# First layer of a two-layer gated cross-attention kernel: three probability buffers, a longer lead of scores over PV, more masks laid by ScalarE

## The diff under test

PT gets a third buffer. ST and the exponential are issued two tiles ahead of PV instead of one, a seed three tiles ahead, and the maxima of the next group must be closed three tiles ahead of its first tile. The planner's condition for a seed is looser by 0.7 us, and the plan then has 235 seeded tiles. To make room in the on-chip memory, the output weight WoX and the dense weight Wd share one buffer: each is loaded again in every batch, in steps of their own (wo_in, wd_in), behind the last reader of the other.

```diff
     def seed(self, m):
-        if self.act + self.SCALAR["seed"] <= self.pe + .25:
+        if self.act + self.SCALAR["seed"] <= self.pe + .25 + 0.7:
...
-            put(46, ("rest",))
+            put(46, ("rest",), ("wo_in", 0))
         else:
             put(8, ("Y", b - 1, 0))
             put(12, ("Y", b - 1, 1))
-            put(13, ("var", b - 1, 1), ("root", b - 1, 1))
-            put(14, ("xn", b - 1, 1))
+            put(13, ("wd_in", b - 1))
+            put(15, ("var", b - 1, 1), ("root", b - 1, 1))
+            put(17, ("xn", b - 1, 1))
...
             put(32, ("F", b - 1, 1))
+            put(34, ("wo_in", b))
...
-            if m + 1 < B * tiles and (m + 1) % NT == 0:
-                while o.closed < (m + 1) // NT + 1:
+            if m + 3 < B * tiles and (m + 3) % NT == 0:
+                while o.closed < (m + 3) // NT + 1:
                     o.piece(late=True)
             if t == 0 and G >= 1:
                 o.other(("copyout", G - 1))
             slot(0)
-            if m + 1 < B * tiles:
-                o.other(("ST", m + 1, 0))
+            if m + 2 < B * tiles:
+                o.other(("ST", m + 2, 0))
             slot(1)
-            if m + 1 < B * tiles:
-                o.other(("ST", m + 1, 1))
-                if m + 2 < B * tiles:
-                    o.seed(m + 2)
-                o.other(("exp", m + 1))
+            if m + 2 < B * tiles:
+                o.other(("ST", m + 2, 1))
+                if m + 3 < B * tiles:
+                    o.seed(m + 3)
+                o.other(("exp", m + 2))
             slot(2)
             o.other(("PV", m))
...
         o.item(("Y", b, 1))
+        o.other(("wd_in", b))
...
-    for step in (("ST", 0, 0), ("ST", 0, 1), ("exp", 0)):
-        o.other(step)
+    for m in range(2):
+        for step in (("ST", m, 0), ("ST", m, 1), ("exp", m)):
+            o.other(step)
...
-        PT = sb("PT", [P, 2, HQ], F32, mA)
+        PT = sb("PT", [P, 3, HQ], F32, mA)
...
-        Wd = sb("Wd", [P, KC, D], F32, mA)
+        Wd = WoX
...
+                elif kind == "wo_in":
+                    b = step[1]
+                    if b:
+                        sp.wait_ge(ring_ready, made["F", b - 1, QT - 1])
                     for j in range(J):
                         for r in range(2):
...
-                                         ).then_inc(loaded_rest, 16)
-                    sp.dma_start(Wd[:], dense.rearrange("(c p) n -> p c n", p=P)).then_inc(loaded_rest, 16)
+                                         ).then_inc(loaded_wo, 16)
+                elif kind == "wd_in":
+                    sp.wait_ge(ring_ready, made["Y", step[1], QT - 1])
+                    sp.dma_start(Wd[:], dense.rearrange("(c p) n -> p c n", p=P)).then_inc(loaded_wd, 16)
...
-                        te.wait_ge(loaded_rest, 16 * (3 * B + 2 * J + 1))
+                        te.wait_ge(loaded_rest, 16 * 3 * B)
+                        te.wait_ge(loaded_wo, 16 * 2 * J * (b + 1))
...
+                    if first:
+                        te.wait_ge(loaded_wd, 16 * (b + 1))
...
-                                       PT[0:w, m % 2, j * Q:(j + 1) * Q], start=(t == 0), stop=(t == NT0 - 1))
+                                       PT[0:w, m % 3, j * Q:(j + 1) * Q], start=(t == 0), stop=(t == NT0 - 1))
...
-                    if m >= 2:
-                        ae.wait_ge(pv_done, m - 1)
-                    ae.activation(PT[0:w, m % 2, :], PS[0:w, 2 + 2 * (m % 2):4 + 2 * (m % 2), :].rearrange("p a n -> p (a n)"),
+                    if m >= 3:
+                        ae.wait_ge(pv_done, m - 2)
+                    ae.activation(PT[0:w, m % 3, :], PS[0:w, 2 + 2 * (m % 2):4 + 2 * (m % 2), :].rearrange("p a n -> p (a n)"),
                                   ACT.Exp, scale=D0 ** -0.5).then_inc(exp_done, 1)
```

More of the change, by code:

```diff
@@ L742, in flamingo_kernel @@
         gate_made = sem("gate_made")
+        loaded_wo = sem("loaded_wo")
+        loaded_wd = sem("loaded_wd")
         x_done = sem("x_done")
```

## The program it belongs to

```python
x = x + tanh(g_xattn[0]) * _L0_xattn_ref(_layernorm(x), ctx, ctx, w_q, w_k, w_v, w_out, mask)
x = x + tanh(g_ffn[0]) * _L0_ffn_ref(_layernorm(x), gate, kernel, bias, lora_A, lora_B, ...)
# _L0_xattn_ref
scores = einsum('bghnd,bgsd->bghns', query, key) / D_HEAD ** 0.5
scores = where(mask, scores, finfo(scores.dtype).min)
attention = softmax(scores, axis=-1)
out = einsum('bghns,bgsd->bghnd', attention, value)
return out.transpose(0, 3, 1, 2, 4).reshape(b, n, D_MODEL) @ w_out.T
# _L0_ffn_ref
base_out = matmul(x, kernel) + bias      # plus two low-rank products
```

## Where the time went without the edit

| | before |
|---|---|
| median of 3 runs | 2480.72 us (2473.38 to 2484.31) |
| profiled execution | 2460.51 us, span 2458.7 us |
| granted TensorE clock, mean | 0.972 |
| TensorE matmul busy | 2359.2 us (96%) |
| VectorE busy | 1570.6 us (64%) |
| ScalarE busy | 1298.3 us (53%) |
| GpSimd busy | 160.5 us (7%) |

### Its profile

How to read it: one execution, slowest core, us unless ns; L and a number is a source line. 1 busy time by engine, 2 the same in 40 slices (tenths; PEclk the granted TensorE clock), 3 DMA queues, 4 the chain that set the end, 5 groups by cost and what they waited for, 6 DMA issues and landing times.

```text
span 2458.7 us, 36616 instructions
## 1 busy us (share of the span) xinstructions
PE 2359.2 (96%) x13312; PEld 1510.4 (61%) x13312; DVE 1570.6 (64%) x3617; ACT 1298.3 (53%) x1636; POOL 160.5 (7%) x158
## 2 busy tenths in 40 slices
PE   7889999899999999999999999999999999999998
PEld 4234443344334533338999777777777777777775
DVE  6555576667666776843454666666676776666664
ACT  1455456555565565662323555555565645555553
POOL 3000000000000023400000000000000000000000
PEclk8889999999999999999999999999999999999998
DMA  5221130004000124504776423333332322233211
GB/s 171 42 81 32 26 96 1 1 11 102 9 1 4 39 63 144 193 1 165 245 246 222 132 66 92 92 92 92 101 91 68 88 63 80 81 92 92 75 26 35
DMA packets 135445, 206.36 MB, mean 84 GB/s; under 512 B 68694, under 2 KB 109150, under 8 KB 131426
## 3 DMA queue, kind: packets, MB, share of 16 engines
q1 hardware_dynamic: 133682, 194.19, 27.5%
q0 software_dynamic: 1584, 9.84, 1.2%
HBM read 133.56 MB, written 54.03 MB: 76 GB/s over the span
## 4 chain that ended last, share of the span: by engine, by line
PE 73%; DVE 4%; ACT 2%; issue 2%; DMA 1%; SPq 0%; DVEq 0%; ACTq 0%
PE PS L1229 9%; PE PS L1376 6%; PE PS L1443 5%; PE PS L1288 5%; PE PS L1494 4%; PE PS L1495 4%; PE PS L1496 4%; PE PS L1524 4%; PE PS L1515 4%; PE PS L1516 4%; PE PS L1360 4%; PE PS L1361 3%; PE PS L1451 1%; PE PS L1459 1%; PE PS L1461 1%
## 5 line engine op out<-in xcount | busy, mean ns | idle before, releaser
L1749 DVE CUSTOM_DVE_ANT_0 junk<-PS,mq 128x400 bf16<-128x400 f32 (+1 forms) x1024 | 558.2, 573 | 246.0 <-PE PS L1288 239.7
L1608 ACT ACTIVATE PT<-PS 128x1024 f32<-128x1024 f32 (+1 forms) x416 | 425.2, 1024 | 369.2 <-PE PS L1361 300.7
L1648 ACT ACTIVATE PT<-PS 128x512 f32<-128x512 f32 (+1 forms) x480 | 285.4, 597 | 388.6 <-PE PS L1496 380.6
L1844 DVE TENSOR_REDUCE pm<-PS 128x1 f32<-128x466 f32 x512 | 316.4, 637 | 69.4 <-PE PS L1443 65.1
L1288 PE MATMUL PS<-KX,QX 96*128 96x400 bf16 (+1 forms) x1024 | 334.1, 346 | 14.3 <-DVE RC L1773 8.6
L1869 DVE TENSOR_TENSOR PL<-PT,PH 128x1024 fp32r<-128x1024 f32 (+1 forms) x240 | 293.5, 1223 | 61.1 <-ACT PH L1656 60.8
L1376 PE MATMUL PS<-PT,VX 128*32 128x256 f32 (+1 forms) x3328 | 272.7, 400 | 18.3 <-ACT OS L1624 11.1
L1656 ACT CAST PH<-PT 128x1024 fp32r<-128x1024 f32 (+1 forms) x240 | 251.9, 1049 | 7.7
L1360 PE MATMUL PS<-QX,KX 98*128 98x512 bf16 (+1 forms) x600 | 235.3, 392 | 15.3 <-DMA QX<-NMT 15.3
L1288 PEld LDWEIGHTS PS<-KX,QX 96*128 96x128 bf16 x1024 | 94.6, 98 | 230.6 <-issue 118.3
L1361 PE MATMUL PS<-mT,identb 128*128 128x512 bf16 (+1 forms) x600 | 234.4, 391 | 0.0
(11 more groups left out here) (201 smaller groups left out, 3686.1 us busy)
## 6 DMA issues: line engine op xcount, KB each, us to landing
VD<-KO SPq DMA_DIRECT2D x48, 384.0 KB, 3.1
KD<-KO SPq DMA_DIRECT2D x36, 384.0 KB, 2.7
WqH<-WQD SPq DMA_DIRECT2D x16, 768.0 KB, 4.3
WqL<-WQD SPq DMA_DIRECT2D x16, 768.0 KB, 5.9
WoH<-WOD SPq DMA_DIRECT2D x16, 768.0 KB, 5.4
WoL<-WOD SPq DMA_DIRECT2D x16, 768.0 KB, 8.0
KX<-KS SPq DMA_DIRECT2D x192, 50.0 KB, 2.2
C<-in_ctxT POOLq DMA_DIRECT2D x3, 3202.0 KB, 14.5
```

What stands on the lines that cost most here:

```text
L1608: ae.activation(PT[0:w, m % 2, :], PS[0:w, 2 + 2 * (m % 2):4 + 2 * (m % 2), :].rearrange("p a n -> p (a n)"), ACT.Exp, scale=D0 ** -0.5).t ...
L1749: ve.tensor_tensor_reduce(junk[:, bank_of[step], 0:w], PS[:, bank(step), 0:w], mq[:, row % QT, s:s + w], 1.0, MASKED, ALU.add, ALU.max, pm ...
L1844: ve.tensor_reduce(pm[:, row, c:c + 1], PS[:, bank1(step), 0:CH1[c][1]], AX.X, ALU.max).then_inc(freed1[bank1(step)], 1)
```

## On the chip

The edit cost 0.64% of the run time.

| | before | after |
|---|---|---|
| median | 2473.38 us (11 runs, 2459.08 to 2484.31) | 2488.16 us (11 runs, 2483.23 to 2495.68) |
| profiled execution | 2460.51 us, span 2458.7 us | 2486.33 us, span 2484.4 us |
| granted TensorE clock, mean | 0.972 | 0.961 |
| matmul busy | 2359.2 us | 2329.4 us |
| ScalarE busy | 1298.3 us | 1411.4 us |

The ratio is 1.0064, with a 95% interval of 1.0043 to 1.0085: slower by 0.6%, where 2428 us was forecast. The profiled execution of before is near the fast end of its runs, so the two traces differ by 25.7 us where the medians differ by 14.8. Each later kernel was timed beside the kernel before anew, whose median was then 2475.7 or 2476.7 us; so differences between kernels that were not timed together carry a shift of some 3 us.

What follows compares the result with a forecast made beforehand. TensorE was taken as the limit in the first layer's attention, roughly 100 to 1130 us. Terms: -52 - 15 + 8 + 5 + 2 = -52 us, giving 2428 us, range 2400 to 2456.

Steps and rivals of the forecast that it cites:

- 52 us saved by 119 masks that ScalarE lays: First layer's attention: 119 more tiles get their mask from ScalarE, each saving TensorE about 0.435 us, 52 us in all.
- 15 us of waits won: TensorE's waits on the maxima's transfer (15 us) and the exponentials (7 us): 15 us back of these 22.
- 15 us lost elsewhere: Allowances: 8 us for new waits on seeds and output copy, 5 us for VectorE, 2 us for the dense weight.
- the forecast price: Two mask matmuls on TensorE, each 0.22 us before its successor: about 0.435 us saved per tile laid by ScalarE.
- the term for the maxima: Group maxima closed a tile before needed: should hide most of the 15 us TensorE waits behind their transfer.
- The rival named, ScalarE as the limit at 2500 us,: TensorE waits 0.6 us per added cast, 71 us against 52, about 2500 us; slower by over 0.5% given 0.04.
- The wait for the output copy: TensorE's 11 us wait for the output copy stays; the copy queues behind more ScalarE work, within an 8 us allowance.
- VectorE, given 5 us,: VectorE must deliver the same score maxima in less time with an earlier deadline; may take 5 us.
- The dense weight: Dense weight now loads inside the tail, with some 13 us to land; 2 us allowed.

## Afterwards

### Why the prediction was wrong

The forecast was 2428 us: 52 us saved by 119 masks that ScalarE lays, and nothing net from the rest, 15 us of waits won and 15 us lost elsewhere. Measured were 2488.2 against 2473.4 us.

**The main cause.** TensorE was given less to do, but more than the gain was spent on waiting for the row maxima, because the change took away the lead with which they used to arrive. TensorE's idle time in the first layer's attention rose from 47 to 104 us, and its mean clock there fell from about 0.98 to 0.95. That stretch, from the first copy of a group's output to the last, grew by 27 us: -52 us of masks at the forecast price, +57 us of idle time, and +22 us that are left and put down to the lower clock. In the ten stretches of 100 us from 100 to 1100 us the granted clocks lack 0.27 in sum before and 0.51 after, which is 54 and 102 us at 1.2 GHz; 48 us more at half speed cost up to 24.

Where the time went, from the first copy of a group's output to that of the 24th group, which ends the third batch, and from there to the last copy (us, idle time of TensorE, mean granted clock):

| kernel | first three batches: time, idle, clock | last batch: time, idle, clock |
|---|---|---|
| before | 787.5, 41, 0.97 | 215.3, 7, 0.99 |
| the change | 775.3, 57, 0.96 | 253.5, 47, 0.91 |
| the change with the old seed condition (121 masks on ScalarE) | 755.9, 23, 0.99 | 229.2, 19, 0.95 |
| the change with both repairs (230 masks on ScalarE; told below) | 757.5, 51, 0.98 | 209.9, 14, 1.00 |

So the change was 12 us ahead of before at the end of the third batch, and lost 38 us in the last. There the maxima had been written 7 to 11 tiles ahead, and there alone SyncE also moves the second layer's weights. Four waits for maxima make 33 of the 47 us of idle time, the longest 21.3 us.

**The step that failed** is the term for the maxima: "closing the maxima a tile before they are needed should hide most of the 15 us", with 5 us for VectorE. Measured: TensorE's waits on the maxima's transfer rose from 17 to 49 us instead of falling (waits that name no releaser counted in), and those at the closing transpose, on VectorE's row maximum, from 1.5 to 17.9. The step took the new deadline for an improvement on what was there. But after the first batch the deadline was not what placed the maxima before: the plan had run up to 11 tiles ahead of it.

The planner lays a score piece early only if, by its own costs, VectorE has emptied a PSUM bank, and the transpose that closes a group's maxima only if VectorE is idle. It charges VectorE 0.66 us a piece, 21.1 us for the 32 of a group. On TensorE a group of 13 tiles at the end of a batch fell from between 25.4 and 26.6 us to 23.5. By the planner's reckoning, VectorE then has hardly time to spare beside its other work, and the maxima came at the deadline, two tiles ahead, almost throughout. On the chip VectorE did not hold the score pieces up: they start 0.50 us apart when they stand in a row, 16 us a group, and in the changed kernel VectorE sat idle for 282 us waiting for them (217 before). It was the order laid down in advance that gave the lead away, on a cost a third too high. The planner with 0.50 us in place of 0.66 would give 220 masks to ScalarE and have the maxima 8 to 29 tiles ahead from the eighth group on; that is worked out from the plan and was not run.

Three measurements hold this up. With the seed condition put back and all other parts of the change kept, the kernel took 2449.6 us, 1.2% faster than before: in the changed kernel the 114 extra masks cost 39 us rather than saving 50, and the rest of the change (third buffer, longer lead, earlier deadline, shared weight buffer) was worth 26 us, where the sum had put it at nothing net. With the looser condition alone in the kernel before, without the longer lead, it took 2576.5 us, 4.0% slower, with the maxima mostly one tile ahead. And with the extra masks kept but the maxima closed without waiting for an idle VectorE (3 to 5 tiles ahead), it took 2461.7 us, 26 us less than the change.

**What the lost slack met.** In the last batch SyncE also loads and stores the second layer's weights, in order with the maxima. One store step waited for GpSimd until 10.5 us after the maxima were ready, and its 3 MB went ahead of them: TensorE stood for 21.3 us. Later it stood for 8.7 us behind 2.5 MB of loads. Before, maxima written some ten tiles ahead passed the same steps without one wait of TensorE on them in the last batch. The prediction did not look at what else stood in that queue. With these transfers issued by GpSimd instead, the changed kernel took 2461.8 us, 26 us less, nearly all of it in the last batch (253.5 to 228.5 us). Spreading the steps on SyncE gave 16 us only, since TensorE still waited 9.4 and 8.0 us for maxima behind loads.

**With both repairs**, the weight transfers on GpSimd and the transpose not held back, the kernel took 2424.5 us, 2.2% faster than before, and its TensorE busy time was 49.6 us lower, which bears out the 0.435 us a tile. That the gain of 52 us equals the forecast is luck. Some 26 us of it came with the rest of the change, before any extra mask, and 25 us with the extra masks and the two repairs together, while the kernel with few masks still waited 16.6 us for maxima in SyncE's queue. Over the first three batches the repaired kernel with 230 masks on ScalarE is no faster than the unrepaired one with 121 (757.5 and 755.9 us): its busy time there is 26 us lower and its idle time 28 us higher, 20 of them at the closing transposes. So what was lost between the change and this kernel is shown; what the extra masks are worth end to end, once nothing delays the maxima, is not, since both repairs were never run with few masks.

**The rival named, ScalarE as the limit at 2500 us,** was the wrong one. The time came near, but TensorE waited 13 us for exponentials and laid masks in after, against 7 before, with ScalarE busy for 68% of the stretch (59% before). **The wait for the output copy** was put at 11 us and more; it fell to 4.4. **VectorE**, given 5 us, is told above: the wait is at the transpose. **The dense weight** loaded in the tail, put at 2 us, cost nothing that can be seen: from the last output copy to the end it is 1351 us before and 1350 after.

**Still open.** The waits on the row maximum at the closing transpose are 18 us after the change and 29 us in the best kernel. In the group that had the 21.3 us wait, the transpose (at 933.88 us) stands right behind the last score piece (at 932.40), so that TensorE waits out that piece's way through VectorE, 1.14 us, although VectorE was idle just before the piece came; whether moving the transpose back by one step ends these waits was not tried. The cost of the lower clock was read from the windows, not measured by itself. Nor was the third buffer run alone, or the planner with a lower cost for a piece.

### What to carry to other kernels

When work is taken off the limiting engine, ask which engine's output has been running ahead of it, and whether that lead survives the new pace. Where a planner fixes the order in advance, its rough costs decide that, not the engines: 0.66 us a piece and 2.5 pieces a tile fill a bare tile of 1.62 us, whereas the 0.50 us of the trace leave a quarter of it free. Take such a cost from the distance between starts, not from durations, which overlap. A small transfer that an engine waits for should not share an in-order queue with steps that wait for another engine or that move megabytes, for it is only safe there as long as it has slack. A deadline in a planner says nothing of where the work lies now: print the lead before and after. And when a repaired kernel lands on the forecast, check term by term whether it got there by the forecast's way.

### What the runs showed of the hardware

- TensorE's clock fell behind short waits: behind two of 1.14 and 1.62 us, 2 us apart, it was at 1.2 GHz from 404 to 408 us, while a single one of 1.30 us shortly before left it at 2.4 GHz. In the kernel with the looser seed condition alone, a mean clock of 0.91 over the attention took back more than the busy time of 230 removed matmuls (954.8 us before, 981.1 us there).
- A 4 KB transfer behind 2.5 MB of loads in SyncE's queue let TensorE go on only 11.1 us after its issue began, and where SyncE stood in a store step that waited for GpSimd, TensorE stood for up to 28.2 us. The same loads and stores issued by GpSimd left no such wait over 2.8 us.
- VectorE's masked maximum over 400 columns lasts 0.57 us and its read 0.08 us in the profile, but in a row such pieces start 0.50 us apart.
